# First attention: score matmuls over 66 rows, and the order of the score block

### Which function is being tuned?

```python
# first attention of the program: 2 sequences x 16 heads, 1024 positions, head width 8
scores = einsum('bhqd,bhkd->bhqk', q, k) / scale
c2p = take_along_axis(einsum('bhqd,hpd->bhqp', q, pos_k), clip(rel + 32, 0, 63))
p2c = take_along_axis(einsum('bhkd,hpd->bhkp', k, pos_k), clip(-rel + 32, 0, 63)).swapaxes(-1, -2)
probs = softmax(scores + (c2p + p2c) / scale)
ctx = einsum('bhqk,bhkd->bhqd', probs, v)
```

### Which lines change?

The far rows are stored twice (66 rows in place of 57). In the queries, the upper set is filled only for the first 64 queries of each tile and the lower set only for the last 64; the rest is cleared once by GpSimd. `kp` and `km` hold the same far rows in both sets; a new operand `kx` holds the diagonal columns, with the far rows of `km` in the upper set and those of `kp` in the lower. So one matmul writes these columns. All bf16 matmuls of a step are issued before its transposes. The band products read all 66 rows, against a table whose added rows are zero, and their semaphore covers seven transfers.

```diff
-KROWS = STACK + FARROWS
+KROWS = STACK + 2 * FARROWS
...
-                    for dst, src in ((q_s[0:STACK, par, :], qh[g]), (kp_s[0:STACK, par, :], kh[g]), (tb_s[:, par, :], tab[g])):
+                    upper, lower = slice(STACK, STACK + FARROWS), slice(STACK + FARROWS, KROWS)
+                    halves = lambda a: a.rearrange("r (t h c) -> r t h c", t=QT, h=2)
+                    q_far, q_rows = halves(qf[g]), q_s[:, par, :]
+                    for dst, src in ((q_s[0:STACK, par, :], qh[g]), (kp_s[0:STACK, par, :], kh[g]), (tb_s[0:STACK, par, :], tab[g]),
+                                     (halves(q_rows[upper])[:, :, 0, :], q_far[:, :, 0, :]),
+                                     (halves(q_rows[lower])[:, :, 1, :], q_far[:, :, 1, :]),
+                                     (kp_s[upper, par, :], kf[0, g]), (kp_s[lower, par, :], kf[0, g])):
                         sp.dma_start(dst, src).then_inc(band_ops[par], 16)
-                    for dst, src in ((q_s[STACK:KROWS, par, :], qf[g]), (kp_s[STACK:KROWS, par, :], kf[0, g]), (km_s[0:STACK, par, :], kh[g]),
-                                     (km_s[STACK:KROWS, par, :], kf[1, g])):
+                    for dst, src in ((km_s[0:STACK, par, :], kh[g]), (km_s[upper, par, :], kf[1, g]), (km_s[lower, par, :], kf[1, g]),
+                                     (kx_s[0:STACK, par], halves(kh[g])[:, :, 0, :]),
+                                     (kx_s[upper, par], halves(kf[1, g])[:, :, 0, :]),
+                                     (kx_s[lower, par], halves(kf[0, g])[:, :, 0, :])):
                         sp.dma_start(dst, src).then_inc(base_ops[par], 16)
...
+                sp.wait_ge(ops_clear, 2)
                 load_head(0, 0)
...
-                        pe.matmul(shared[:, k, 0:P + 1], q_s[0:STACK, par, ts], tb_s[:, par, 0:P + 1], start=True,
+                        pe.matmul(shared[:, k, 0:P + 1], q_s[:, par, ts], tb_s[:, par, 0:P + 1], start=True,
                                   stop=True)
-                        mm = pe.matmul(shared[:, k, P + 1:BW], kp_s[0:STACK, par, ts], tb_s[:, par, P + 1:BW],
+                        mm = pe.matmul(shared[:, k, P + 1:BW], kp_s[:, par, ts], tb_s[:, par, P + 1:BW],
                                        start=True, stop=True)
...
+                    cuts = ((0, lo, kp_s[:, par, :]), (lo, lo + 64, None), (lo + 64, SEQ, km_s[:, par, :]))
+                    turns = [kt for kt in (t - 1, t, t + 1) if 0 <= kt < QT]
                     for bank in range(2):
                         b0, b1 = bank * 512, (bank + 1) * 512
...
+                        todo = [(max(c0, b0), min(c1, b1), k) for c0, c1, k in cuts if max(c0, b0) < min(c1, b1)]
+                        closed = not any(b0 <= kt * P < b1 for kt in turns)
+                        for j, (c0, c1, k) in enumerate(todo):
+                            rhs = kx_s[:, par, t, :] if k is None else k[:, c0:c1]
+                            mm = pe.matmul(scores[:, s % 2, bank, c0 - b0:c1 - b0], q_s[:, par, lo:lo + P], rhs, start=j == 0,
+                                           stop=closed and j == len(todo) - 1, skip_group_check=True)
+                    for j, kt in enumerate(turns):
+                        bank, at = kt * P // 512, kt * P % 512
+                        last = j == len(turns) - 1 or turns[j + 1] * P // 512 != bank
+                        mm = pe.matmul(scores[:, s % 2, bank, at:at + P],
+                                       pwin[:, par, kt, (t - kt + 1) * P:(t - kt + 2) * P], ident[:], start=False,
+                                       stop=last, is_transpose=True, skip_group_check=True)
                     mm.then_inc(base_done, 1)
...
-                            pe.wait_ge(base_ops[par], 64 * (i + 1))
+                            pe.wait_ge(base_ops[par], 96 * (i + 1))
...
-                                pe.wait_ge(band_ops[1 - par], 48 * (i + 1 + par))
+                                pe.wait_ge(band_ops[1 - par], 112 * (i + 1 + par))
...
+                pool.memset(q_s[:], 0.0).then_inc(ops_clear, 1)
+                pool.memset(tb_s[:], 0.0).then_inc(ops_clear, 1)
                 pool.memset(v_s[:], 0.0).then_inc(v_clear, 1)
```

More of the change, by code:

```diff
@@ L505, in attn_a_heads @@
         km_s = st.sb("km", [KROWS, 2, SEQ], BF16)
-        tb_s = st.sb("tb", [STACK, 2, 2 * (P + 1)], BF16)
+        kx_s = st.sb("kx", [KROWS, 2, QT, 64], BF16)
+        tb_s = st.sb("tb", [KROWS, 2, 2 * (P + 1)], BF16)
         band = st.sb("band", [P, 2, QT, P])
@@ L528, in attn_a_heads @@
         band_ops, base_ops = ([st.sem(f"{n}_ops{i}") for i in range(2)] for n in ("band", "base"))
+        ops_clear = st.sem("ops_clear")
         win_stored = st.sem("win_stored")
@@ L689, in _ @@
                 pe.wait_ge(corners, 6)
-                pe.wait_ge(band_ops[0], 48)
+                pe.wait_ge(band_ops[0], 112)
                 for pair in range(PAIRS):
```

### Where does the old version spend its time?

One profiled execution on the slowest core, in us unless ns is written; L12 is line 12 of the kernel. 1 busy time (PEld: TensorE's weight loads), 2 busy tenths in 40 slices (PEclk: granted clock), 3 DMA queues, 4 the chain that ended last, 5 costly groups with the idle time before them and its releaser, 6 DMA issues. The chain is left out here.

```text
span 3326.9 us, 63636 instructions
## 1 busy us (share of the span) xinstructions
PE 2613.7 (79%) x22422; PEld 1565.6 (47%) x22422; DVE 2124.3 (64%) x3639; ACT 1490.7 (45%) x2334; POOL 1019.5 (31%) x1347
## 2 busy tenths in 40 slices
PE   3799999999985778775857967964888888876667
PEld 1466666666663564553324734732333333334545
DVE  4476777777777756755978638646666555545454
ACT  2355555555553444433215425421444444443443
POOL 2233333333324414311967017011222222221111
PEclk7598999999997889887988978976888777778898
DMA  7344444444421101100002002014111111100000
GB/s 184 92 111 102 102 114 114 109 115 113 109 71 48 32 15 40 27 14 3 0 29 50 6 24 50 7 40 153 40 38 39 38 38 40 42 12 12 8 12 20
DMA packets 222883, 184.23 MB, mean 55 GB/s; under 512 B 39748, under 2 KB 191896, under 8 KB 220696
## 3 DMA queue, kind: packets, MB, share of 16 engines
q1 hardware_dynamic: 222744, 182.35, 21.5%
HBM read 103.02 MB, written 60.25 MB: 49 GB/s over the span
## 5 line engine op out<-in xcount | busy, mean ns | idle before, releaser
L2238 ACT ACTIVATE dh_probT<-dh_tt 128x1024 f32<-128x1024 f32 x288 | 291.8, 1028 | 370.7 <-PE dh_tt L2010 370.7
L739 DVE TENSOR_REDUCE ah_negmax<-ah_scores 128x1 f32<-128x1024 f32 x256 | 313.5, 1225 | 8.9
L762 ACT ACTIVATE ah_probT<-ah_turned 128x512 f32<-128x512 f32 x256 | 152.9, 597 | 358.5 <-PE ah_turned L636 358.5
L808 POOL TENSOR_TENSOR ah_far<-ah_masks,ah_raw 128x512 f32<-128x512 f32 x128 | 134.3, 1049 | 577.7 <-ACT ah_raw L768 577.3
L2171 DVE TENSOR_REDUCE dh_tile_max<-dh_sa 128x8 f32<-128x1024 f32 x192 | 234.7, 1222 | 108.4 <-PE dh_sa L1975 108.0
L636 PE MATMUL ah_turned<-ident_s,ah_prob 128*128 128x128 f32 x2048 | 287.0, 285 | 1.4 <-ACT ah_prob L783 1.4
L783 ACT ACTIVATE ah_prob<-ah_scores,ah_negmax 128x1024 f32<-128x1024 f32 x256 | 284.0, 1109 | 0.0
L736 DVE TENSOR_TENSOR ah_scores<-ah_scores,ah_cwin 128x256 f32<-128x256 f32 (+1 forms) x256 | 106.6, 416 | 260.4 <-PE ah_scores L622 138.8
L636 PEld LDWEIGHTS ah_turned<-ident_s,ah_prob 128*128 128x128 f32 x2048 | 246.0, 153 | 2.3 <-issue 2.2
L2039 PE MATMUL dh_outp<-dh_probT,dh_v 128*32 128x512 f32 (+3 forms) x1536 | 232.7, 650 | 2.6 <-ACT dh_outT L2243 2.3
L724 DVE COPY ah_probT<-ah_turned 128x512 f32<-128x512 f32 x256 | 176.8, 691 | 22.8 <-PE ah_turned L636 20.7
(11 more groups left out here) (481 smaller groups left out, 5926.4 us busy)
## 6 DMA issues: line engine op xcount, KB each, us to landing
aa_win<-ah_band SPq DMA_DIRECT2D x128, 256.0 KB, 3.9
ah_pwin<-aa_win SPq DMA_DIRECT2D x128, 192.0 KB, 3.4
ah_cwin<-aa_win SPq DMA_DIRECT2D x128, 192.0 KB, 3.8
ffn0a_v_prev<-ffn0a_v_own SPq DMA_DIRECT2D x14, 520.0 KB, 4.5
ffn1a_v_prev<-ffn1a_v_own SPq DMA_DIRECT2D x14, 520.0 KB, 4.8
dh_q_s<-df_qh SPq DMA_DIRECT2D x64, 96.0 KB
dh_k_s<-df_kh SPq DMA_DIRECT2D x64, 96.0 KB
dh_q_t<-df_qh SPq DMA_DIRECT2D x64, 96.0 KB, 2.4
```

Of the source, the lines that this page charges most:

```text
L739: dve.tensor_reduce(negmax[:, s % 2:s % 2 + 1], row, AX.X, ALU.max, negate=True).then_inc(max_ready, 1)
L762: act.activation(probT[:, s % 2, 0:QT // 2, :], turned[:, 0:QT // 2, :], ACT.Copy).then_inc(kept_a, 1)
L2238: act.activation(probT[:, j], tt[:, (TS * par + j) % 2], ACT.Exp).then_inc(exp_done, 1)
```

### What were the times without the change?

| | |
|---|---|
| median of 3 runs | 3339.26 us (3327.37 to 3370.0) |
| the profiled execution | 3328.67 us, span 3326.9 us |
| TensorE busy over the span | 2613.7 us (79%) |
| VectorE, ScalarE, GpSimd busy | 2124.3, 1490.7, 1019.5 us |
| score matmuls | 1216, from 91.9 to 985.1 us |
| TensorE busy, 400 to 600 us | 188.4 of 200 us, granted clock 1.00 |
| VectorE and ScalarE busy, 400 to 600 us | 148.0 and 118.3 us |

### Did it help?

The edit cost 2.2% of the run time.

The kernel after takes 3401.77 us (median of 4, 3393.03 to 3403.72) against 3333.32 us before (median of 4): ratio 1.0217, 95% interval 1.0169 to 1.0264. The change costs 68 us, or 2.2%.

A forecast was written before the change was run, and what follows sets the result against it. It took TensorE to bound the first attention, with ScalarE's and VectorE's loops almost as long. It summed -29 (score block) + 37 (wait) + 4 (clearing) = +12 us on a median of 3339, and predicted 3347 us, range 3315 to 3378.

The forecast's parts named there:

- What bounds the stage: First attention: TensorE, busy 95% of the time, with ScalarE's and VectorE's loops almost as long.
- The score block saves 0.9 us per head: First attention's score block: estimated 1.5 us per head, 48 us; counted as 0.9 us, 29 us, because of ScalarE's loop.
- The savings were largest where bf16 and f32 work alternate: Score block: steps 3 and 4 save 0.35 us each, steps 0 to 2 0.2, steps 5 to 7 0.08.
- The longer wait costs 1.2 us per head: Next head's band products wait for seven transfers, not three; the last starts 1.6 us later: 1.2 us per head, 37 us.
- Nothing takes it up: Band products' longer wait, 37 us, is not absorbed elsewhere, since ScalarE waits behind these products.
- The way to a slower time, 3412 us: Seven transfers land 2.5 us later, score block gains nothing, 32 x 2.3 us lost; over 2% slower had chance 0.06.
- Clearing the buffers, 4 us once: GpSimd clears two buffers ahead of the loads, adding about 4 us once; 1,024 columns there took about 1 us.

The follow-up runs named there:

- the last two runs: The kernel after with the next head's loads issued ahead of the window loads, 3321.25 us; and the kernel after unchanged on the same chip, 3429.16 us.

### Why was the prediction wrong?

The forecast was 3347 us, within 2%: 29 us gained in the score block, 37 us lost in a longer wait, 4 us for clearing buffers. (These terms give +12 us, which on the 3339 us it started from makes 3351.) The kernel took 3401.77 us. The step that failed is the sum's lack of any term for the clock, together with its choice of what sets the pace; the wait itself was sized nearly right.

**Main cause.** In the first attention a head takes as long as one round of the load queue: issue the loads, wait for them at the band products, make the bands, store them, wait for the store, issue the window loads, and only then the loads of the next head. The change put four more transfers into the wait of that round, and TensorE, idle for 2.8 us instead of 0.75 us ahead of the band products, went on at half clock (1.2 GHz) in every head. Per head the round grew from 27.28 to 30.39 us: 1.43 us from the loads' issue to the band products, 1.36 us from the band products of step 0 to those of step 1 (4.95 instead of 3.59 us, at half clock), 0.3 us in the rest. The second part is the clock's: at full clock that step of the changed kernel takes 3.20 us, so the half clock costs about 1.75 us there and hides the 0.3 us that the shorter score block saves. That the queue is in the round is shown by the kernel after with nothing changed but the order in which the queue issues: with the loads of the next head ahead of the window loads it took 3321.25 us instead of 3429.16 us on the same chip, and a head 27.86 instead of 31.08 us. 1.8 us of this came out of the queue's own part, from the second store to the next loads, and 1.6 us out of the step behind the band wait, where TensorE now idled 1.2 instead of 3.5 us and the clock mostly stayed up.

Point by point (band 0 to band 3 are TensorE's band products for the next head, made in the first four steps of a head):

- *What bounds the stage.* The prediction named TensorE, "95%" busy (94% from 200 to 1000 us), with ScalarE's and VectorE's loops close behind. This step failed first. The queue was never looked at as a loop, though the rows of before had it: its loads were issued 0.3 or 0.6 us after the window loads of the head before, in 27 of 28 heads. TensorE idled only 0.75 us per head for them, which looked like a detail and was the slack between two loops of almost equal length.
- *The score block saves 0.9 us per head.* As a saving of TensorE's steps it was no overestimate: at full clock the three steps from band 0 to band 3 took 10.92 us in the kernel before and 9.92 us with the changed score block, where the prediction had 0.6 us for them. As a saving of time it was wrong. Of these steps only the first, 3.52 against 3.20 us, counts in full in the queue's round, which the timelines suggest and no run tested; time saved in the others ends in a longer wait. With band products on 48 rows and three transfers waited for, the changed kernel gained 0.74% on before.
- *The savings were largest where bf16 and f32 work alternate.* With the order of the block alone put back to bank by bank, it made no difference to the steps at full clock: from band 0 to band 3 10.04 us at the least, against 10.02. So nearly all of the 1 us seems owed to the single matmuls in place of the pairs.
- *The longer wait costs 1.2 us per head.* Right in kind and near in size: 1.43 us. Two errors offset each other: the last of the seven transfers started 3.1 us later than the last of the three did, not 1.6, since the strided far rows of the queries follow one another at about 1 us where 0.4 to 0.5 us had been taken from the plain ones; but TensorE went on 1.6 us behind its start, against 3.3 us for the table's, the last of the three.
- *"Nothing takes it up".* Right, but a term was missing: the clock. The kernel before had only short waits in most heads, and stretches at half clock until 152 us and from 312 to 339 us, which the prediction didn't ask about. With the kernel before merely made to wait for seven transfers, and all its arithmetic kept, the time rose by 1.75%, with the transfers only 0.65 us later than in the trace of the kernel before, from another chip: in 14 of 26 heads the clock fell and the head took 34.4 us instead of 28.0. How the loss of the changed kernel splits is known only roughly. With the wait filled by spare matmuls, heads at full clock took 29.4 us and the others 30.6, which puts the clock at 1.2 us per head, on a chip where the kernel after itself has no run; the step behind the wait puts it at 1.75 us.
- *The size of the loss.* It seems to depend on how much the kernel before loses to the clock by itself. On the chip of the first measurement that was little (granted clock 0.869 over the whole kernel, against 0.847 after), and the change cost 2.2%. On the chip of the last two runs the kernel before had 0.846 and the kernel after 0.843, and the change cost 1.1%.
- *The way to a slower time, 3412 us.* The prediction named a case that comes near the measured time: the transfers land 2.5 us later, nothing is gained, and 2.3 us are lost per head. The nearness is luck: they let TensorE go on 1.43 us later, and most of the rest was the clock, which that case left out.
- *Clearing the buffers, 4 us once.* The first loads were issued 1.1 us later and the score matmuls began 2.4 us later, the longer list of transfers included.

**Still open.** Why the other chips take 0.3 to 0.4 us longer to land the store, and what the head period and the clock by head of the kernel before are on them, was not measured.

### What carries over to other kernels?

Where one queue issues everything, follow it through a whole period as one would follow an engine: if its next issue comes right behind its last one, it is a loop of its own, and a longer transfer list costs full time, while faster compute saves only where it lies in that loop. A small wait per iteration is the place to look for it. And a transfer that a wait doesn't need should not share its semaphore, least of all ahead of TensorE, where in the kernel after each of the last 29 band waits, 1.6 to 4.2 us, was followed by several microseconds at half clock.

### What did the runs show of the hardware?

- Strided loads are dear to issue: 72 runs of 64 bf16 elements took 0.85 us of the queue (median of 64 in the kernel after), nine full rows 0.28 us (in the kernel before).
- The granted clock fell behind waits of TensorE of about 2 us in the middle of work that was otherwise dense: after 1.87 us of idle time it was 0.51 for the next 6.5 us, with TensorE busy 6.45 us of them. Ahead of the fall it had been 1.00. The length of the wait alone did not decide: behind one of 1.72 us in the kernel before (band wait of the head begun at 171.60 us) the clock stayed at 1.00, and behind one of 1.22 us (the head begun at 307.20 us) it fell.
- The landing of the same 256 KB store differed from chip to chip: 3.8 to 3.9 us on one, 4.1 to 4.2 us on the others, and in the same kernel the period of a head was 0.7 us longer on one of them, through the loop of the queue.
